# Windowed attention block: head 0's maxima added in PSUM, a position block moved, table constants issued earlier

**Profile.** The page is one execution under the profiler, slowest core; times in us unless marked ns, Lnnn a source line. Parts: engine busy times, 40 slices in busy tenths (PEclk is TensorE's granted clock), DMA queues, the critical chain, the costliest instruction groups (busy, mean ns, idle before and its releaser), DMA issues.

```text
span 150.7 us, 3852 instructions
## 1 busy us (share of the span) xinstructions
PE 135.7 (90%) x1471; PEld 110.4 (73%) x1473; DVE 91.7 (61%) x233; ACT 85.2 (57%) x203; POOL 60.0 (40%) x113
## 2 busy tenths in 40 slices
PE   6956499999798799999999999998998999999993
PEld 2433178898677678888888888775775899988992
DVE  0799945836565959776678676332478986810010
ACT  0499624987047184876679777678816283215300
POOL 8449681899995424255662700000005006000000
PEclk9999959999999659999999999999999999999999
DMA  5990999785499441456442000001400000030011
GB/s 153 288 173 1 225 210 205 193 224 169 137 255 257 132 141 62 123 169 204 145 154 85 1 5 3 5 0 18 145 0 0 4 0 0 0 104 4 0 52 52
DMA packets 9362, 15.45 MB, mean 103 GB/s; under 512 B 3152, under 2 KB 6464, under 8 KB 9344
## 3 DMA queue, kind: packets, MB, share of 16 engines
q0 software_dynamic: 2752, 7.91, 22.4%
q1 hardware_dynamic: 5488, 6.55, 15.4%
q10 hardware_dynamic: 1104, 0.74, 2.2%
HBM read 6.04 MB, written 0.79 MB: 45 GB/s over the span
## 4 chain that ended last, share of the span: by engine, by line
PE 68%; ACT 12%; DVE 11%; issue 3%; DMA 3%; ACTq 1%; SPq 0%; DVEq 0%
PE bank L949 18%; PE bank L1174 10%; PE bank L1077 6%; PE bank L1109 5%; PE bank L1045 5%; DVE nm L862 5%; PE bank L973 4%; PE bank L1050 3%; PE bank L1065 3%; DMA x_sb<-x 3%; ACT relb_hi L647 2%; PE bank L1116 2%; PE bank L1161 2%; PE bank L1158 2%; ACT shared L620 2%
## 5 line engine op out<-in xcount | busy, mean ns | idle before, releaser
L862 DVE TENSOR_REDUCE nm<-bank 98x2 fp32r<-98x392 f32 (+1 forms) x72 | 39.1, 597 | 15.1 <-PE bank L1051 8.4
L704 ACT ACTIVATE probs<-bank 98x392 f32<-98x392 f32 (+1 forms) x72 | 31.0, 486 | 15.6 <-ACT nm_row L685 6.4
L394 POOL DMA_DIRECT2D augk<-qk_hi x24 | 11.8, 492 | 20.4 <-PE bank L1085 14.7
L1077 PE MATMUL bank<-augq,augk 128*98 128x196 f32 x96 | 19.2, 285 | 0.4 <-ACT probs L704 0.4
L575 POOL TENSOR_TENSOR x_sb<-x_sb,rows 128x192 f32<-128x192 f32 x8 | 4.7, 616 | 37.2 <-DVE xn L448 37.2
L1045 PE MATMUL bank<-augk,augq 127*98 127x196 f32 x96 | 17.8, 276 | 0.1
L1174 PE MATMUL bank<-probs,shared 128*128 128x192 f32 x96 | 16.1, 326 | 0.0
L1174 PEld LDWEIGHTS bank<-probs,shared 128*128 128x128 f32 x96 | 15.7, 190 | 0.2
L730 ACT ACTIVATE shared<-bank,cols 128x512 f32<-128x512 f32 x12 | 8.0, 689 | 11.8 <-PE bank L949 11.8
L949 PE MATMUL bank<-tok,fc_hi_w 128*128 128x256 f32 (+1 forms) x48 | 13.5, 347 | 0.8 <-DVE tok L785 0.5
L1077 PEld LDWEIGHTS bank<-augq,augk 128*98 128x98 f32 x96 | 12.9, 174 | 1.4 <-ACT probs L704 0.7
(11 more groups left out here) (100 smaller groups left out, 259.5 us busy)
## 6 DMA issues: line engine op xcount, KB each, us to landing
augk<-qk_hi POOLq DMA_DIRECT2D x24, 76.2 KB, 2.3
augq<-qk_hi SPq DMA_DIRECT2D x24, 64.0 KB, 2.5
augk<-c_keys POOLq DMA_DIRECT2D x1, 1525.0 KB, 12.6
augq<-rel_hi SPq DMA_DIRECT2D x16, 64.0 KB, 3.1
augq<-rel_lo POOLq DMA_DIRECT2D x16, 64.0 KB, 3.0
augk<-qk_lo POOLq DMA_DIRECT2D x12, 76.2 KB, 2.3
augq<-qk_lo SPq DMA_DIRECT2D x12, 64.0 KB, 2.5
probs<-w_fc SPq DMA_DIRECT2D x1, 576.0 KB, 4.1
```

What stands on the lines that cost most here:

```text
L394: eng.dma_start(to.bitcast(F32), of.bitcast(F32)).then_inc(moved, 16)
L704: nc.scalar.activation(e[0:rows_, at], ps[0:rows_, 0:at.stop - at.start], ACT.Exp, scale=HD ** -0.5).then_inc(drained[b], 1)
L862: nc.vector.tensor_reduce(to, src.rearrange("p (s k) -> p s k", s=2), AX, ALU.max, negate=True).then_inc(drained[b], 1)
L1077: ins = nc.tensor.matmul(ps[0:HALF, half * GRID:(half + 1) * GRID], part(k, u, half), q[:, u * IMG:u * IMG + GRID], start=True, stop=True)
```

**Starting point.**

- Median of 3 executions: 153.41 us (153.25 to 154.74)
- The profiled execution, its own time: 152.48 us
- Its span in the profile: 150.7 us
- TensorE matmuls busy: 135.7 us (90%)
- VectorE busy: 91.7 us (61%)
- ScalarE busy: 85.2 us (57%)
- GpSimd busy: 60.0 us (40%)

**Computes.**

```python
h = layer_norm(x, ln1_g, ln1_b)                 # x: 4 x 16 x 16 x 192
win = window_partition(h)                       # 14 x 14 windows of the padded image
q, k, v = qkv(win)                              # 12 heads of 16 channels
attn = (q * 16 ** -0.5) @ k.T + rel_h + rel_w   # rel: q times tables of relative positions, per row and column
attn = softmax(attn)
x = x + window_unpartition((attn @ v) @ proj_w + proj_b)
m = layer_norm(x, ln2_g, ln2_b)
return x + gelu(m @ fc1_w + fc1_b) @ fc2_w + fc2_b
```

**Patch.** Head 0 gets no row of maxima: its scores are computed on 127 rows, and further matmuls add the negated maxima to them in PSUM, with `nm` broadcast as the weights and an identity as the moving side. Its scores are spread among the maxima steps. The two position blocks stand after head 0's and head 1's last score, and their splits are cut into four pieces each. The dummy matmuls (`warm`) after head 0's row are gone. On GpSimd, the masks and the constants of slots 1 to 5 are issued once the weights have landed, before the weight differences instead of after them. The first two heads' moves of position terms are issued head by head.

```diff
-        for n in range(NH):
-            maxima[UNITS * (n + 1) + (1 if n else -1)].append(("maxrow", n, 0))
+        for n in range(1, NH):
+            maxima[UNITS * (n + 1) + 1].append(("maxrow", n, 0))
...
-                ahead = min(LEAD + k + min(k // 3, 2), UNITS + 3 + 2 * k)
+                ahead = min(LEAD + k + min(k // 3, 2), 4 + 3 * k)
...
-                if n == 0 and u == 0:
-                    steps.append(("relb", 0))
                 steps.append(("score", n, u))
-                if n == 0 and u == 4:
-                    steps.append(("relb", 1))
                 if n and u == PV_AT:
                     steps += [("pv", n - 1, k) for k in range(PV_PARTS)]
+                steps += REL_STEPS.get((n, u), [])
...
+REL_STEPS = {(0, 5): [("relb", 0)], (1, 5): [("place_lo", 0, 1), ("relb", 1)],
+             (1, 1): [("place_hi", 0, 0)], (1, 2): [("place_lo", 0, 0)], (1, 3): [("place_hi", 0, 1)],
+             (2, 1): [("place_hi", 1, 0)], (2, 3): [("place_lo", 1, 0)], (2, 4): [("place_hi", 1, 1)], (3, 0): [("place_lo", 1, 1)]}
...
             load_constants(slice(0, 1), keys_loaded)
+            for n in range(2):
+                pool.wait_ge(qkv_loaded[n], 16 * (n + 1))
+            pool.dma_start(augq[ROW_MASK[0]:ROWS:STEP], c_queries.unsqueeze(1).to_broadcast([PAD, RING, T])).then_inc(masks_loaded, 16)
+            load_constants(slice(1, RING), more_keys_loaded)
             pool.wait_ge(normed1[0], 1)
...
-            pool.dma_start(augq[ROW_MASK[0]:ROWS:STEP], c_queries.unsqueeze(1).to_broadcast([PAD, RING, T])).then_inc(masks_loaded, 16)
-            load_constants(slice(1, RING), more_keys_loaded)
...
+            def score_with_maxima(u):
+                s = ("score", 0, u)
+                q, k = augq[0:ROW_MAX, 0], augk[0:ROW_MAX, 0]
+                if u == 0:
+                    pe.wait_ge(ident_rounded, 1)
+                ps = claim(pe, s)
+                if u < B:
+                    for half in range(2):
+                        nc.tensor.matmul(ps[0:HALF, half * GRID:(half + 1) * GRID], part(k, u, half), q[:, u * IMG:u * IMG + GRID],
+                                         start=(half == 0), stop=False, skip_group_check=True)
+                    read(pe, ("max", 0, u))
+                    to = ps[0:HALF, 0:2 * GRID].rearrange("p (k h n) -> p k h n", k=2, h=2)
+                    ones = ident_r[:].unsqueeze(1).to_broadcast([HALF, 2, HALF])
+                    for half in range(2):
+                        ins = nc.tensor.matmul(to[:, :, half], nm[:, maxima_of(0), half, u:u + 1].to_broadcast([HALF, HALF]), ones,
+                                               start=False, stop=(half == 1), skip_group_check=True)
...
-                elif s[0] == "place":
-                    for d in range(2):
-                        rel_hi_part(("relb", s[1]), rows_b(d), relb_hi[rows_b(d)], d, s[1], relb_hi_done)
+                elif s[0] == "place_hi":
+                    _, e, d = s
+                    rel_hi_part(("relb", e), rows_b(d), relb_hi[rows_b(d)], d, e, relb_hi_done)
...
-            def warm_again(*_):
-
-                warm(("score", 0, 2), WARM_MAXROW)
```

More of the change, by code:

```diff
@@ L84 @@
 PV_PARTS = 3
-WARM_FIRST, WARM, WARM_HEADS, WARM_MAXROW = 20, 5, 2, 3
+WARM_FIRST, WARM, WARM_HEADS = 20, 5, 2
 V_FIRST, V_BEFORE = 5, (2, 3, 5)
@@ L157, in block_kernel @@
         probs = sb("probs", [128, 2, P_ALL])
-        nm = sb("nm", [HALF, 2, 3, B], F32R)
+        nm = sb("nm", [HALF, 3, 3, B], F32R)
         ident_r = sb("ident_r", [HALF, HALF], F32R)
@@ L219, in block_kernel @@
                 k = UNITS * n + u
-                ahead = min(LEAD + k + min(k // 3, 2), UNITS + 3 + 2 * k)
+                ahead = min(LEAD + k + min(k // 3, 2), 4 + 3 * k)
                 steps += sum(maxima[at:ahead], [])
                 at = ahead
-                if n == 0 and u == 0:
[L224 to L227, removed]
-                    steps.append(("relb", 0))
                 steps.append(("score", n, u))
-                if n == 0 and u == 4:
-                    steps.append(("relb", 1))
                 if n and u == PV_AT:
                     steps += [("pv", n - 1, k) for k in range(PV_PARTS)]
+                steps += REL_STEPS.get((n, u), [])
                 if n == NH - 2 and u < 2 * (NT - 1):
                     steps.append(("turn", u // 2, u % 2))
-        for e in range(2):
-            steps.insert(steps.index(("maxrow", e + 1, 0)) + 1, ("place", e))
+        for k, s in zip(V_BEFORE, values[V_FIRST:]):
+            steps.insert(steps.index(("max", 0, k)), s)
         steps += [("pv", NH - 1, u) for u in range(PV_PARTS)] + [("turn", NT - 1, k) for k in range(2)]
@@ L243, in block_kernel @@
             if s[0] == "relb":
-                take(s, banks["pv"][s[1]])
-            elif s[0] not in ("warm", "place") and (s[0] != "pv" or s[2] == 0):
+                take(s, banks["pv"][1 - s[1]])
+            elif s[0] not in ("place_hi", "place_lo") and (s[0] != "pv" or s[2] == 0):
                 k = kinds[s[0]]
@@ L431, in move_rel_lo, with maxima_of, rows_of_maxima @@
             move_rel(eng, rel_lo_moved, n, d, ROW_LO[d], rel_lo, relb_lo)
+        def maxima_of(n):
+            return n % 2 if n else 2
+        def rows_of_maxima(n):
+            return (n + 1) // 2 if n % 2 else n // 2
         def pace(eng, n):
@@ L480, in _ @@
             move_q(sp, 1)
-            for d in range(2):
-                move_rel_hi(sp, 0, d)
-                move_rel_hi(sp, 1, d)
+            for n in range(2):
+                for d in range(2):
+                    move_rel_hi(sp, n, d)
             for n in range(2, NH):
@@ L543, in _ @@
             move_k(pool, 1)
-            for d in range(2):
-                move_rel_lo(pool, 0, d)
-                move_rel_lo(pool, 1, d)
+            for n in range(2):
+                for d in range(2):
+                    move_rel_lo(pool, n, d)
             move_k(pool, 2)
@@ L682, in _ @@
                     ps = arrive(act, s)
-                    if n >= 2:
-                        act.wait_ge(nm_loaded[n % 2], 16 * (n // 2))
+                    if n >= 3:
+                        act.wait_ge(nm_loaded[n % 2], 16 * (rows_of_maxima(n) - 1))
                     nc.scalar.copy(nm_row[:, n % 2], ps[0:B, 0:IMG]).then_inc(drained[b], 1)
@@ L849, in _, with zero_pv @@
                     rel_lo_part(key, rows_a(d), rel_lo[rows_a(d), d], rel_hi[rows_a(d), d], d, e, rel_hi_done, 2 * e + d + 1).then_inc(drained[turn[key][0]], 1)
+            def zero_pv(k):
+                pv_bank, m = turn[("pv", k, 0)]
+                dve.wait_ge(drained[pv_bank], m - 1)
+                nc.vector.memset(bank[pv_bank][:, 0:IMG], 0.0).then_inc(pv_zeroed, 1)
+            zero_pv(0)
             for s in steps:
@@ L854, in _ @@
                     ps = arrive(dve, s)
-                    if n >= 2 and u == 0:
+                    if n >= 3 and u == 0:
                         arrive(dve, ("maxrow", n - 2, 0))
                     if u < B:
-                        src, to = ps[0:HALF, 0:2 * GRID], nm[:, n % 2, 0:2, u]
+                        src, to = ps[0:HALF, 0:2 * GRID], nm[:, maxima_of(n), 0:2, u]
                     else:
                         k = 2 * (u - B)
-                        src, to = ps[0:STRIP], nm[0:STRIP, n % 2, 2, k:k + 2]
+                        src, to = ps[0:STRIP], nm[0:STRIP, maxima_of(n), 2, k:k + 2]
                     nc.vector.tensor_reduce(to, src.rearrange("p (s k) -> p s k", s=2), AX, ALU.max, negate=True).then_inc(drained[b], 1)
[L863 to L869, removed]
+                elif s[0] == "place_lo":
+                    _, e, d = s
+                    last = rel_lo_part(("relb", e), rows_b(d), relb_lo[rows_b(d)], relb_hi[rows_b(d)], d, e, relb_hi_done, 2 * e + d + 1)
+                    if d:
+                        last.then_inc(drained[turn[("relb", e)][0]], 1)
+                        if e == 0:
+                            zero_pv(1)
                 elif s[0] == "turn":
@@ L1058, in max_row @@
                 ps = claim(pe, s)
-                if n == 0:
-                    pe.wait_ge(ident_rounded, 1)
                 for u in range(UNITS - 2, UNITS):
@@ L1064, in max_row @@
                     first, keys = SPAN[m]
-                    ins = nc.tensor.matmul(ps[0:B, first:first + keys], nm[0:keys, n % 2, m], ident_r[0:keys, 0:keys], start=True, stop=True)
+                    ins = nc.tensor.matmul(ps[0:B, first:first + keys], nm[0:keys, maxima_of(n), m], ident_r[0:keys, 0:keys], start=True, stop=True)
+                fill(s, ins)
+            def score_with_maxima(u):
[14 more added lines that the diff above has]
+                                               start=False, stop=(half == 1), skip_group_check=True)
+                elif u == B:
+                    pad = ps[0:HALF, 0:2 * B * STRIP].rearrange("p (k b n) -> p k b n", k=2, b=B)
+                    for half in range(2):
```

(23 more changed lines are left out.)

**Effect.** The kernel now needs 2.0% more time.

| | before | changed |
|---|---|---|
| Median | 153.36 us | 156.24 us |
| Single times | 153.25 to 154.74 | 155.21 to 157.53 |
| Ratio, 95% interval | | 1.0199 (1.0149 to 1.025) |
| The profiled execution, its own time | 152.48 us | 155.35 us |
| Its span | 150.7 us | 153.5 us |

What follows compares the result with a forecast made beforehand. No engine was taken to bound the kernel throughout before head 2's first score, TensorE from there on. That score 6.5 us earlier, less 1.5 us for ScalarE, gave a 5.0 us gain: 148.4 us, range 146.8 to 150.9 us.

Steps and rivals of the forecast that it cites:

- the sum: From head 0's first maxima to head 2's first score: that score near 52.5 us instead of 59.02, 6.5 us earlier.
- that fixed start: Head 0's first maxima: taken at about 34.3 us, as before, with the maxima counted from 34.8 us.
- The rival: Early constants delay first loads about 2 us, half clock returns, ScalarE's pieces cost 4 us: 155 us; slower over 1%, 0.05.
- The stretch from first maxima to head 2's first score: Stage ahead of head 2: from about 34.3 us to near 52.5 us, its end 6.5 us earlier than before.
- The half clock: TensorE at clock 0.50, 51.60 to 57.00 us, before head 2: about 2.7 us of the 6.5 us gained.
- The 18 maxima: Ahead of the first position block: 18 at about 0.55 us each, from 34.8 us to near 44.6 us.
- The work from the first position block on: TensorE before head 2: two position blocks, head 1's scores, first product with v, eight more maxima; about 7.9 us.
- The give-back in heads 2 and 3: ScalarE's 1.67 us for a block's parts falls twice into heads it fills for some 4.2 of 4.43 us; 1.5 us off.
- the stage behind: From head 2's first score on: 4.43 us a head with TensorE full, that stage and all after only shifting.
- head 0's wait for its row: In head 0: the change removes this wait, made of three small matmuls, a ScalarE copy and a transfer.

**Why the prediction was wrong.**

**The main cause: VectorE stood still in the first norm, which the sum had left out.** The sum began at head 0's first maxima, at 34.3 us as before. The failed step is that fixed start. In the changed kernel the first maxima come at 37.15 us, because one normalisation of VectorE takes 3.07 us instead of 0.37 us, while GpSimd runs its eight weight differences (each weight less its rounded high part) right behind the issues of the table constants (issues 9.18 to 10.94 us, differences 11.02 to 15.02 us). With the constants issued late again, and the rest of the change kept, the kernel took 154.13 us against 153.92 us for the kernel before, ratio 1.000 (0.9927 to 1.0074), and the first maxima stood at 34.41 us. With the early constants alone in the kernel before, it took 155.88 us, ratio 1.0125 (1.0069 to 1.0181), with a normalisation of 4.17 us. The 2.82 us at the first maxima are the 2.8 us by which the span grew. Some 0.9 us of the later normalisation is not the early issue's: the last image's statistics end at 7.39 us instead of 6.48, the constants are issued only at 9.18 us, and in another kernel with the constants as early the statistics ended at 6.04 us. The early constants alone cost 1.25% and the whole change 1.99%; with overlapping intervals, it is open whether the rest of the change lost time too.

GpSimd's differences and the tensor-scalar and cast instructions that were held all work between SBUF tiles. The Trainium skill, "SBUF — State Buffer", section "Who interferes with whom", says that such VectorE instructions can take the port pair that VectorE shares with GpSimd, and that whoever comes second waits until the first instruction is done. That an instruction of VectorE is held while GpSimd works agrees with the traces. That it waits for one instruction does not: it stood through six to eight differences of about 0.5 us (3.07, 3.99 and 4.17 us in three kernels), and where the issues were late or 2 us away from the differences, casts beside the same differences took 0.29 to 0.40 us. The measurement decides: VectorE stood for 3 us or more only where the differences followed the issue directly, and the mechanism stays open. Beside an issue alone the longest was one cast of 0.78 us.

**The rival named the place and not the cause.** The strongest way to the other side was 155 us, by constants that delay the first loads by 2 us, a half clock that comes back, and ScalarE's pieces of the position splits. The time came near by luck. The constants were to blame, but not by the loads: with the constants just as early and the differences behind the normalisations, the kernel took 153.77 us, ratio 0.9993 (0.9933 to 1.0053).

**The stretch from first maxima to head 2's first score was forecast at 18.2 us (34.3 to 52.5) and took 23.24 us** (37.15 to 60.39), against 24.69 us before. Three terms were mis-sized, by about 1.65, 1.8 and 1.5 us, which make up the 5.0 us that the stretch took too long. The clock, in the changed kernel's stretches (us, PE, PEld, DVE, ACT, POOL, PEclk, DMA share, GB/s):

```profile
42.00:49.40 7.40, 6.94 (x61) 5.54 (x61) 6.62 (x13) 2.43 (x5) 7.10 (x15) 1.00 0.91 218
49.40:56.20 6.80, 6.80 (x86) 5.63 (x89) 2.93 (x6) 2.52 (x7) 2.38 (x5) 0.50 0.90 223
```

- The half clock, booked as a gain of 2.7 us, came back for 6.80 us at 0.50. The pause of 1.58 us that had stood ahead of it was gone, and the clock fell all the same. With twenty dummy matmuls in head 0's scores (and the constants issued late) it stayed at 1.00, and the first position block to head 2's first score took 9.40 us. In the changed kernel this takes 11.05 us (49.34 to 60.39), so some 1.65 us is the clock's, an estimate across two kernels. The dummies cost more than that, and the kernel took 154.67 us, ratio 1.0128 (1.0042 to 1.0214).
- The 18 maxima were to take 9.8 us (34.8 to 44.6) and took 11.63 us (37.58 to 49.21), as VectorE's timeline shows: the instructions were sized right, but VectorE waits three times, 1.75 us in all, while TensorE does products for the values, stands behind a copy of them, or does head 0's scores.

```profile
37.58 1.51 DVE L874 TENSOR_REDUCE nm<-bank 98x2 fp32r<-98x392 f32 x3 [3.42 <-PE bank L1057]
39.47 0.57 DVE L874 TENSOR_REDUCE nm<-bank 98x2 fp32r<-98x392 f32 x1 [0.38 <-PE bank L1057]
40.86 6.53 DVE L874 TENSOR_REDUCE nm<-bank 60x2 fp32r<-60x512 f32 x12 [0.82 <-PE bank L1063]
47.93 1.28 DVE L874 TENSOR_REDUCE nm<-bank 60x2 fp32r<-60x512 f32 x2 [0.55 <-PE bank L1063]
```

- The work from the first position block on was put at 7.9 us and takes 9.40 us even at full clock.

**The give-back in heads 2 and 3 had about the right size and the wrong engine, so its size was luck.** 1.5 us were taken off for ScalarE, which was said to be filled for some 4.2 of a head's 4.43 us. That reading was wrong: in the kernel before it was busy for 3.21 us of a head, and issued a transfer for 0.58 us more (us, PE, PEld, DVE, ACT, POOL, PEclk, DMA share, GB/s):

```profile
59.02:63.45 4.43, 4.38 (x74) 3.71 (x73) 3.26 (x8) 3.21 (x8) 1.79 (x5) 1.00 0.54 158
```

The two heads took 10.19 us (60.39 to 70.58) instead of 8.87 us (59.02 to 67.89), 1.32 us more. TensorE's two pauses there, 0.82 and 0.45 us, end with VectorE: two position splits stand between head 4's maxima, and ScalarE had done its parts of them by 62.98 and 65.41 us.

```profile
63.81 0.75 DVE L820 TENSOR_TENSOR relb_lo<-bank,relb_hi 64x448 fp32r<-64x448 f32 x2
64.49 1.62 DVE L874 TENSOR_REDUCE nm<-bank 60x2 fp32r<-60x512 f32 x3
66.14 1.03 DVE L820 TENSOR_TENSOR relb_lo<-bank,relb_hi 64x384 fp32r<-64x384 f32 x2
```

**What held:** the stage behind shifts unchanged (+2.69 us at head 4's first score, +2.8 us at the end), and head 0's wait for its row is gone. In sum the head stage gained 1.45 us and gave back 1.32 us, so nothing was left against the 2.82 us lost ahead of it.

**What to carry to other kernels.**

An issue moved ahead of an engine's other work moves that work too: look at what the engine does next, and at which instructions of other engines it will then stand beside. Here the list of GpSimd looked free between 5.4 and 9.3 us, but the moved issues waited for the weights until 9.18 us, so the differences began right behind them, at 11.02 us instead of 9.31 us, and a critical normalisation of VectorE stood still beside them. In one execution with the constants early and the differences 2 us behind their issue, the kernel took 151.5 us against a median of 153.23 us before: a hint, from a single time, that the order and not the early issue was at fault. But its early half clock was shorter too (11.1 to 14.5 us, against about 12 to 18.5 us in the changed kernel). And a pause ahead of a clock drop may not be its only cause: do not book the half clock as a gain until a trace shows it gone.

**What the runs showed of the hardware.**

An instruction of VectorE between SBUF tiles (0.3 to 0.4 us) stood for 3.07, 3.99 and 4.17 us when GpSimd began a series of eight tensor-tensor instructions within 0.2 us of having issued large transfers. Beside the same series without the issue ahead of it, or 2 us behind it, normalisations and casts took 0.58 us at most; beside the issue alone one cast took 0.78 us. VectorE's tensor-tensor instructions on the tokens took 0.62 to 0.81 us beside the series and about 0.42 us behind it. And TensorE's clock fell from 1.00 to 0.50 at about 49.4 us although no pause had been over 0.54 us since one of 1.53 us that ended at 37.15 us, after a stretch in which TensorE kept step with VectorE's maxima.
